# Attention with a lag of four steps between exponentials and products, and scaling moved ahead of the last products

### Which function is being tuned?

```python
q = x @ W_q.T + b_q
k = x @ W_k.T + b_k
v = x @ W_v.T + b_v
z = (1.0 / math.sqrt(512)) * (q @ k.T)
spare_z = z * adj
spare_z = jnp.where(spare_z == 0.0, -10000.0, spare_z)
attn = jax.nn.softmax(spare_z, axis=1)
x = _layernorm(x + jax.nn.relu(attn @ v), axis=-1)
```

### What was edited?

Four things are changed. (1) The products of a pair ran 3 steps behind its exponentials; now each runs 4 behind, or less where the ring of 6 transposed blocks would be full (`min` in PRODUCT_STEP); the stages behind the products move one step later too, and G is made in step 2 and taken in steps 3 and 5 where it was 1, 2 and 4. (2) `take_out` added the product and the shares and then scaled the sum, two operations for each tile once all products of the pair were there. Now `scale_shares` scales the shares and adds the bias as soon as the row sums are known, and `take_out` is one operation (the product scaled, plus that), which for the even tile waits only up to product 12. (3) In the last pair the products of items 10 and 13 come last (both of the odd tile), where 10 came before S4, so that the even tile's last product, 12, ends sooner. (4) During pair 0 the next G is made in step 8 and taken in 9 and 11. GpSimd's building of T1 to T4 waits for the first 20 tiles of V where it waited for all 26.

```diff
--- before.py
+++ after.py
@@ -64,13 +64,22 @@
     FACTOR_STEP = [step for step, at in enumerate(FACTORS_AT) for _ in at]
     NF = len(FACTORS)
 
-    LAG_F, LAG_E, LAG_V = 1, STEPS, STEPS + 3
-    LAG_S, LAG_N = 2 * STEPS, LAG_V + STEPS
-    LAG_U = LAG_V + FACTOR_STEP[FACTORS.index("S2")] + 1
-    LAST_STEP = LAG_N + COUNT
-    G_STEP, G_TAKE_STEPS = 1, (2, 4)
     RING, STAGES, PT_RING = 4, 4, 6
     LEAD_A = RING - 1
+    LAG_F, LAG_E, LAG_P = 1, STEPS, 4
+
+
+    FACTOR_STEP_ON = FACTOR_STEP + [STEPS + step for step in FACTOR_STEP[:PT_RING]]
+    PRODUCT_STEP = [min(FACTOR_STEP[k] + LAG_P, FACTOR_STEP_ON[k + PT_RING]) for k in range(NF)]
+    LAG_S, LAG_N = 2 * STEPS, STEPS + PRODUCT_STEP[-1] + 1
+    LAG_U = STEPS + PRODUCT_STEP[FACTORS.index("S2")] + 1
+    LAST_STEP = LAG_N + COUNT
+    G_STEP, G_TAKES = 2, (1, 3)
+
+
+    ORDER = list(range(NF))
+    LAST_ORDER = [k for k in range(NF) if FACTORS[k] not in (10, 13)] + [FACTORS.index(10), FACTORS.index(13)]
+    G_STEPS = [8] + [G_STEP] * (PAIRS - 1)
     assert TILES % 2 == 0 and BLOCKS % 2 == 1 and D == BLK and chunks[-1] == 2
 
 
@@ -239,6 +248,23 @@
             if not known(s):
                 return []
             return [p * NF + k for k in range(NF) if FACTOR_STEP[k] == j]
+
+        def order_of(p):
+            return LAST_ORDER if p == PAIRS - 1 else ORDER
+
+        def products_at(s):
+
+            found = []
+            for p in range(max(0, (s - 3 * STEPS) // STEPS), min(PAIRS, s // STEPS)):
+                order = order_of(p)
+                at = [max(PRODUCT_STEP[k] for k in order[:i + 1]) for i in range(NF)]
+                found += [p * NF + k for k, step in zip(order, at) if (p + 1) * STEPS + step == s]
+            return found
+
+        def multiplied_by(f):
+
+            p, k = divmod(f, NF)
+            return p * NF + order_of(p).index(k) + 1
 
         def factor_of(f):
             p, k = divmod(f, NF)
@@ -368,7 +394,7 @@
 
                 sp.wait_ge(p_low, f + 1)
                 if f >= PT_RING:
-                    sp.wait_ge(multiplied, f + 1 - PT_RING)
+                    sp.wait_ge(multiplied, multiplied_by(f - PT_RING))
                 else:
                     sp.wait_ge(t_built, 16)
                 sp.dma_start(pT_of(f).rearrange("p h c r -> p (h c) r"), stage_of(f).rearrange("p h n -> p (h n)"),
@@ -410,7 +436,7 @@
 
             pool.wait_ge(a_product, KD)
             pool.wait_ge(r_dot, TILES)
-            pool.wait_ge(v_low, TILES)
+            pool.wait_ge(v_low, second.stop)
             f_1, f_3, f_2, f_4 = full
             nc.gpsimd.tensor_tensor(f_1, B11[:, :, 0, :], B11[:, :, 1, :], ALU.add).then_inc(t_built, 1)
             nc.gpsimd.tensor_tensor(f_3, B12[:, :, 0, :], B12[:, :, 1, :], ALU.add).then_inc(t_built, 1)
@@ -566,7 +592,7 @@
 
             def copy_sum_1(p):
 
-                act.wait_ge(multiplied, factor_index(p, "S2") + 1)
+                act.wait_ge(multiplied, multiplied_by(factor_index(p, "S2")))
                 wait(act, stored[0], 16 * p)
                 copy(y[0][:, left], sum_1).then_inc(sum_1_copied, 1)
 
@@ -580,8 +606,8 @@
                 if known(s):
                     scale_adj(s)
                 p, j = divmod(s, STEPS)
-                if j in G_TAKE_STEPS and p + 1 < PAIRS:
-                    take_g(p + 1, G_TAKE_STEPS.index(j))
+                if p + 1 < PAIRS and j - G_STEPS[p] in G_TAKES:
+                    take_g(p + 1, G_TAKES.index(j - G_STEPS[p]))
                 if known(s - LAG_E):
                     exponentials(s - LAG_E)
                 for f in factors_at(s - LAG_E):
@@ -769,22 +795,27 @@
                 dve.wait_ge(total_ready, t + 1)
                 nc.vector.reciprocal(inverse[odd][:, :], total[odd][:, :]).then_inc(inverse_ready, 1)
 
-            def take_out(p, odd):
+            def scale_shares(p, odd):
 
                 t = 2 * p + odd
                 dve.wait_ge(inverse_ready, t + 1)
-                dve.wait_ge(multiplied, (p + 1) * NF)
                 dve.wait_ge(shares_added, 4 * (p + 1))
-                nc.vector.tensor_tensor(y[odd][:, :], o_bank[odd][:, :], y[odd][:, :], ALU.add).then_inc(out_taken, 1)
-                dve.wait_ge(out_taken, t + 1)
                 if t == 0:
                     dve.wait_ge(bv_loaded, 16)
                 nc.vector.scalar_tensor_tensor(out=y[odd][:, :], in0=y[odd][:, :], scalar=inverse[odd][:, :],
-                                               in1=bv_rows[:, :], op0=ALU.mult, op1=ALU.add).then_inc(out_scaled, 1)
+                                               in1=bv_rows[:, :], op0=ALU.mult, op1=ALU.add).then_inc(shares_scaled, 1)
+
+            def take_out(p, odd):
+
+                t = 2 * p + odd
+                dve.wait_ge(multiplied, multiplied_by(factor_index(p, (12, 13)[odd])))
+                dve.wait_ge(shares_scaled, t + 1)
+                nc.vector.scalar_tensor_tensor(out=y[odd][:, :], in0=o_bank[odd][:, :], scalar=inverse[odd][:, :],
+                                               in1=y[odd][:, :], op0=ALU.mult, op1=ALU.add).then_inc(out_taken, 1)
 
             def add_residual(p, odd):
                 t = 2 * p + odd
-                dve.wait_ge(out_scaled, t + 1)
+                dve.wait_ge(out_taken, t + 1)
                 dve.wait_ge(x_loaded[odd], ALL_X[odd] + 16 * p + 16 * len(pieces(t)))
                 nc.vector.scalar_tensor_tensor(out=y[odd][:, :], in0=y[odd][:, :], scalar=0.0, in1=x_in[odd][:, :],
                                                op0=ALU.max, op1=ALU.add).then_inc(resid_added, 1)
@@ -838,9 +869,10 @@
                 p, j = divmod(s - LAG_S, STEPS)
                 if j in (0, 1) and 0 <= p < PAIRS:
                     sum_up(p, j)
+                    scale_shares(p, j)
                 p, j = divmod(s, STEPS)
-                if j - 1 in G_TAKE_STEPS and p + 1 < PAIRS:
-                    take_g(p + 1, G_TAKE_STEPS.index(j - 1))
+                if p + 1 < PAIRS and j - 1 - G_STEPS[p] in G_TAKES:
+                    take_g(p + 1, G_TAKES.index(j - 1 - G_STEPS[p]))
 
             for s in range(LAST_STEP):
                 dve_step(s)
@@ -981,9 +1013,9 @@
                 if known(s):
                     scores(s)
                 p, j = divmod(s, STEPS)
-                if j == G_STEP and p + 1 < PAIRS:
+                if p + 1 < PAIRS and j == G_STEPS[p]:
                     g_columns(p + 1)
-                for f in factors_at(s - LAG_V):
+                for f in products_at(s):
                     times_v(f)
 
             for s in range(LAST_STEP):
```

More of the change, by code:

```diff
@@ L197, in graph_attention_kernel @@
             "probs_ready", "p_high", "p_low", "multiplied", "combined"))
-        t_built, sum_1_copied, shares_added, out_scaled = (sem(n) for n in (
-            "t_built", "sum_1_copied", "shares_added", "out_scaled"))
+        t_built, sum_1_copied, shares_added, shares_scaled = (sem(n) for n in (
+            "t_built", "sum_1_copied", "shares_added", "shares_scaled"))
         pT_landed = [sem(f"pT_landed{i}") for i in range(PT_RING)]
```

### What does the profiler show before the change?

The page is one execution under the profiler, slowest core; times in us unless marked ns, Lnnn a source line. Parts: engine busy times, 40 slices in busy tenths (PEclk is TensorE's granted clock), DMA queues, the critical chain, the costliest instruction groups (busy, mean ns, idle before and its releaser), DMA issues.

```text
span 1037.7 us, 15693 instructions
## 1 busy us (share of the span) xinstructions
PE 1017.4 (98%) x5708; PEld 560.7 (54%) x5708; DVE 734.4 (71%) x1342; ACT 442.6 (43%) x1008; POOL 57.7 (6%) x49
## 2 busy tenths in 40 slices
PE   8999999999999999999999999999999999999985
PEld 4445554655645646546556556465465565554643
DVE  6883887669578497496695684974966956859664
ACT  4643346344254354353442543533534425443441
POOL 0001920000000000000000000000000000000000
PEclk9999999999999999999999999999999999999998
DMA  9871245637437348266374373482663743735562
GB/s 284 205 171 32 72 112 127 117 84 167 112 86 173 82 102 183 71 147 139 82 172 105 89 172 82 98 187 71 140 145 80 164 113 91 169 96 137 117 143 71
DMA packets 283880, 129.46 MB, mean 125 GB/s; under 512 B 248870, under 2 KB 252197, under 8 KB 283804
## 3 DMA queue, kind: packets, MB, share of 16 engines
q1 hardware_dynamic: 281168, 123.72, 51.5%
q10 hardware_dynamic: 2636, 4.75, 1.5%
HBM read 61.32 MB, written 6.81 MB: 66 GB/s over the span
## 4 chain that ended last, share of the span: by engine, by line
PE 93%; DVE 3%; DMA 2%; issue 1%; SPq 1%; ACT 0%; POOL 0%; POOLq 0%; DVEq 0%
PE bank L853 18%; PE bank L854 18%; PE bank L855 18%; PE bank L971 13%; PE bank L970 13%; PE bank L969 13%; DVE probs L712 1%; DMA pT<-stage 1%; DVE probs L708 1%; DMA T<-in_x_dram 1%; DMA adj_ring<-in_adj_dram 0%; DVE G L693 0%; DVE y L778 0%; DVE stage L730 0%; DVE row_stats L792 0%
## 5 line engine op out<-in xcount | busy, mean ns | idle before, releaser
L853 PE MATMUL bank<-xT,G 128*128 128x512 f16 (+1 forms) x728 | 264.9, 364 | 1.5 <-DVE probs L708 1.4
L854 PE MATMUL bank<-xT,G 128*128 128x512 f16 (+1 forms) x728 | 264.8, 364 | 0.0
L855 PE MATMUL bank<-xT,G 128*128 128x512 f16 (+1 forms) x728 | 264.8, 364 | 0.0
L969 PE MATMUL bank<-V,pT 128*128 128x512 f16 (+1 forms) x676 | 234.6, 347 | 3.2 <-DMA pT<-stage 2.3
L971 PE MATMUL bank<-V,pT 128*128 128x512 f16 (+1 forms) x676 | 234.8, 347 | 0.0
L970 PE MATMUL bank<-V,pT 128*128 128x512 f16 (+1 forms) x676 | 234.8, 347 | 0.0
L708 DVE SCALAR_TENSOR_TENSOR probs<-bank,r_all,adj_ring 128x512 f32<-128x512 f32 (+1 forms) x182 | 128.8, 708 | 114.4 <-PE bank L855 114.0
L730 DVE TENSOR_TENSOR stage<-probs,stage 128x512 f16<-128x512 f32 (+1 forms) x130 | 81.8, 630 | 74.7 <-ACT stage L442 74.6
L712 DVE SCALAR_TENSOR_TENSOR probs<-probs 128x512 f32<-128x512 f32 (+1 forms) x182 | 125.7, 691 | 6.2
L442 ACT ACTIVATE stage<-probs 128x512 f16<-128x512 f32 (+1 forms) x136 | 80.0, 588 | 117.1 <-DMA pT<-stage 114.4
L718 DVE TENSOR_REDUCE mins<-probs 128x1 f32<-128x512 f32 (+1 forms) x182 | 117.9, 648 | 6.2
(11 more groups left out here) (118 smaller groups left out, 1094.1 us busy)
## 6 DMA issues: line engine op xcount, KB each, us to landing
adj_ring<-in_adj_dram SPq DMA_DIRECT2D x150, 256.0 KB, 2.8
x_in<-in_x_dram SPq DMA_DIRECT2D x27, 256.0 KB, 3.0
out_dram<-y SPq DMA_DIRECT2D x25, 256.0 KB, 2.7
pT<-stage SPq DMA_TRANSPOSE x221, 2.8
adj_ring<-in_adj_dram SPq DMA_DIRECT2D x25, 127.5 KB, 2.9
T<-in_x_dram ACTq DMA_DIRECT2D x8, 256.0 KB, 3.0
adj_ring<-in_adj_dram SPq DMA_DIRECT2D x6, 224.0 KB, 2.5
x_in<-in_x_dram ACTq DMA_DIRECT2D x5, 256.0 KB, 2.9
```

Source lines behind the costliest of these rows:

```text
L853: nc.tensor.matmul(dst, lhs[0], rhs[0], start=(j == 0), stop=False)
L854: nc.tensor.matmul(dst, lhs[0], rhs[1], start=False, stop=False)
L855: return nc.tensor.matmul(dst, lhs[1], rhs[0], start=False, stop=(j == n - 1))
L969: nc.tensor.matmul(target, own[:, 0, i, :], values[:, i, 0, :], start=begins and i == 0, stop=False)
```

### What were the times without the change?

| | |
|---|---|
| median of 3 runs | 1041.3 us |
| profiled execution, its own time | 1039.86 us |
| its span in the profile | 1037.7 us |
| TensorE (PE) busy | 1017.4 us, 98% |
| VectorE (DVE) busy | 734.4 us, 71% |
| ScalarE (ACT) busy | 442.6 us, 43% |
| GpSimd (POOL) busy | 57.7 us, 6% |
| granted TensorE clock, whole span | 0.996 |
| last matmul's end | 1026.85 us |

### What was predicted before the run?

TensorE was taken to set the time, so only its few waits and what follows its last matmul could give: 5.0 + 2.05 = 7.0 us off 1041.3, rounded down to a gain giving 1034.8 us; range 1032 to 1038.5.

### Faster or slower?

Change in run time: -0.8%.

The changed kernel took 1032.81 us (median of 4 runs, 1032.39 to 1033.86), the kernel before 1040.93 us (4 runs). The ratio is 0.992, 95% interval 0.9903 to 0.9938: 8.1 us less. The profiled execution took 1033.86 us, with a span of 1031.7 us.

A forecast was written before the change was run, and what follows sets the result against it.

The forecast's parts named there:

- TensorE sets the time, and more lag gives nothing in the middle: Middle of the run: TensorE has no gap, 80.00 us busy of 80, so products one step later change nothing there.
- the way to the other side that was named: Fuller transpose ring delays adjacency loads, stalling scores 0.3 us in each of 13 pairs, 3 us at start: 1042 us; slower 0.03.
- The drain, 5.0 us expected: Last pair: four steps of lag and VectorE's earlier release cover the 2.3 and 0.9 us waits and the slow matmuls.
- the wait of 0.9 us: First product of the last pair waits for VectorE to free the accumulator; expected to be covered.
- the wait of 2.3 us: TensorE's longest wait, in the last pair when scores are over and products are eaten twice as fast; expected to be covered.
- the slow matmuls: Nine matmuls behind the 2.3 us wait, 0.43 us apart instead of 0.22; cost 1.85 us, expected to go.
- the cover by products: One whole and one half product more, about 3.9 us of matmul, left when the last scores end, help cover the waits.
- Behind the last matmul, 2.05 us expected: After the last matmul: one VectorE operation of about 0.73 us instead of two additions and two scalings, 2.05 us less.
- The even tile's early end: After the last matmul: brings nothing more, as the even tile's residual still stands behind the odd tile's operation.
- The first pair, booked at zero: Start: VectorE's third scores about 5 us sooner, GpSimd 10 us or more earlier but beside G; zero, plus or minus 1.5 us.
- The waits on VectorE's scores, 1.4 us: First pair: VectorE, slowed beside GpSimd's table building, paces the scores and TensorE waits 1.4 us.

### Why was the prediction right, and which of its reasons were not?

**The main cause.** Of the 8.1 us, the larger part comes from scaling the shares ahead of the last products: done alone it took the kernel before from 1040.43 to 1034.0 us, and taken out of the changed kernel it cost 5.0 us (1037.8 us). About 2.2 us of it lie behind the last matmul and 1.1 us at the last pair's first product; the rest is a shorter wait on a transposed block in the last pair. The fourth step of lag gives the rest of the drain: alone 2.7 us (1037.69 us), and taken out of the changed kernel 1.3 us (1034.13 us). The two overlap, since both heal the same wait.

**TensorE sets the time, and more lag gives nothing in the middle.** Right. Before the change TensorE was busy 80.00 us of 80 from 900 us on, and after it 60.00 us of 60; the way to the other side that was named, a full transpose ring holding back the adjacency loads and with them the scores, left no wait of TensorE in the trace.

**The drain, 5.0 us expected.** The size was right, the reason only in part. From the first scores to the last matmul the change saved 6.8 us. About 5.2 us of that lie in the last pair, counted from the start of one matmul to the start of the next: 1.1 us round the wait of 0.9 us, 2.4 us round the wait of 2.3 us, and 1.7 us in the slow matmuls behind it, which the prediction had at 1.85. The step that failed is the cover by products: one and a half products more, 3.9 us of matmul, left over when the last scores end, which were to bridge both waits, with VectorE's earlier release and its two operations fewer beside them. The products are there: with four steps of lag alone, TensorE had 12.9 us of the previous pair's products behind the last scores instead of 9.0. But VectorE waits for the last of them before it goes on, so its idle time only grew, from 3.07 to 3.93 us, and the wait of 0.9 us stayed whole. And with the lag back at three and all else as changed, the wait on item 8's transposed block was 1.1 us and no matmul was slow: of the 5.2 us only 1.4 came back. That the sum of 5.0 us came out is therefore in part luck.

What did most of it is VectorE's order. It works through its code in order, so while it waits for the previous pair's products to take them out, it makes no halves for the transposes of the last pair. Before, it was held until the pair's last product had ended, and then had two operations for each tile. These are its operations in the kernel before (start, length, line, operation, idle before it):

```profile
989.24 0.69 DVE L778 TENSOR_TENSOR y<-bank,y 128x512 f32<-128x512 f32 x1 [3.07 <-PE bank L971]
989.97 0.75 DVE L782 SCALAR_TENSOR_TENSOR y<-y,inverse,bv_rows 128x512 f32<-128x512 f32 x1
990.64 0.68 DVE L730 TENSOR_TENSOR stage<-probs,stage 128x512 f16<-128x512 f32 x1
991.24 0.68 DVE L778 TENSOR_TENSOR y<-bank,y 128x512 f32<-128x512 f32 x1
991.96 0.75 DVE L782 SCALAR_TENSOR_TENSOR y<-y,inverse,bv_rows 128x512 f32<-128x512 f32 x1
```

and with the scaling ahead alone:

```profile
990.37 0.75 DVE L813 SCALAR_TENSOR_TENSOR y<-bank,inverse,y 128x512 f32<-128x512 f32 x1 [1.03 <-PE bank L1003]
991.03 0.68 DVE L756 TENSOR_TENSOR stage<-probs,stage 128x512 f16<-128x512 f32 x1
991.66 0.75 DVE L813 SCALAR_TENSOR_TENSOR y<-bank,inverse,y 128x512 f32<-128x512 f32 x1
```

In the first the idle time ends 0.08 us behind the pair's last matmul, whose end is 989.16; in the second about 1.25 us ahead of it, since the even tile waits only for product 12 while 13, six matmuls 0.22 us apart, is still to come (its end is then about 991.62). That is 1.3 us of earlier release, and two operations fewer make another 1.4 us: about 2.8 us in all. The transpose of item 8 bears it out. The SyncE queue issued it at 1003.59 before the change, 14.4 us behind the pair's last matmul, and at 1003.29 with the scaling ahead alone, 11.7 us behind it: 2.8 us sooner. The wait of 0.9 us is VectorE's too, since the last pair's first product needs the accumulator that `take_out` empties: it was gone with the scaling ahead alone, and back in full with the scaling put back. How much of this comes from waiting for product 12 only and how much from the operation fewer was not tried apart.

The fourth step moves `take_out`, and in the SyncE queue a store and a load, one step later in the order. In the kernel before, item 8's transpose stands behind those of A12 and S1, the store and the load:

```profile
999.81 2.58 SPq L374 DMA_TRANSPOSE pT<-stage  x2
1002.45 0.58 SPq L364 DMA_DIRECT2D out_dram<-y  x1
1003.12 0.37 SPq L311 DMA_DIRECT2D x_in<-in_x_dram  x1
1003.59 3.88 SPq L374 DMA_TRANSPOSE pT<-stage  x2
```

With four steps of lag alone it stands ahead of them:

```profile
1001.12 3.88 SPq L400 DMA_TRANSPOSE pT<-stage  x2
1005.05 0.58 SPq L390 DMA_DIRECT2D out_dram<-y  x1
1005.73 0.40 SPq L337 DMA_DIRECT2D x_in<-in_x_dram  x1
```

The pair's last matmul ended at 989.09 there, so the transpose was issued 12.0 us behind it instead of 14.4, and its product started at 1005.72 with no wait over 0.1 us. About 0.9 us of these 2.4 are VectorE's, which had item 8's half ready 12.0 us behind that matmul instead of 12.9; the rest is the queue. So what the lag gives is, by these rows, a place in the order and not the products left over. No run moves `take_out`, or the store and the load, without the lag, so this stays a reading of two traces.

**The slow matmuls.** They were expected to vanish with the wait, and did, also where a wait of 1.1 us remained. The clock shows it. The stretch behind the 2.3 us wait in the kernel before (columns: length, busy of PE, PEld, DVE, ACT, POOL, granted clock, DMA share, GB/s), then the same stretch with the scaling ahead alone, where the wait was 0.8 us:

```profile
1008.00:1012.00 4.00, 3.90 (x11) 1.47 (x12) 1.39 (x2) 1.97 (x4) 0.00 (x0) 0.57 0.91 243
```

```profile
1008.00:1012.00 4.00, 3.99 (x24) 2.26 (x24) 1.39 (x2) 1.96 (x4) 0.00 (x0) 1.00 1.03 266
```

In the first the granted clock is 0.57, near the 1.2 GHz level, and 11 matmuls fit; in the second it is the 2.4 GHz level and 24 fit. Both stretches count as nearly fully busy, so the busy share hides it. The Trainium skill ("TensorE: Matmul & The Clock Gate", section "Wait — 56ns, not 53.3ns?") gives 426.7 ns from start to start at 512 columns at the lower level and 215.7 ns at the higher; the trace agrees, with 0.43 and 0.22 us. The same 4.2 us (2.3 us of wait and 1.85 us of slow matmuls) is brought down to 0.8 us by the scaling alone and to 0.3 us by the lag alone, which is why the two parts' single gains, 6.4 and 2.7 us, add to more than 8.1.

**Behind the last matmul, 2.05 us expected.** Right: 10.85 us became 8.64 us, and it is 10.78 us with the scaling put back. One operation stands between the last product and the residual instead of four. The even tile's early end gave nothing more, as said, because its residual still stands behind the odd tile's operation.

**The first pair, booked at zero.** Too low, and for the wrong part. The waits on VectorE's scores, 1.4 us, went, and 0.6 us came ahead of the first scores. The step that failed is that making G in step 8 would matter. With G back in step 2 the stretch from the first scores to the last matmul was 923.57 us, as in the changed kernel; with GpSimd's late start put back it was 924.78 us and TensorE waited 1.2 us on VectorE's scores. The reading that fits is that it counts for how long VectorE's scores run beside GpSimd: the first scores start at 99.5 us and the table building now ends at 124.9 us, where they started at 96.4 us and it ended at 135.1 us. The price is that VectorE's first G falls into it and takes 1.31 us instead of 0.69. Two rows of VectorE in the kernel before, one beside GpSimd's work and one behind it:

```profile
134.55 1.12 DVE L712 SCALAR_TENSOR_TENSOR probs<-probs 128x512 f32<-128x512 f32 x1
...
137.08 0.69 DVE L712 SCALAR_TENSOR_TENSOR probs<-probs 128x512 f32<-128x512 f32 x1
```

The net 0.6 us of the early start (1.2 less 0.6) is read from traces; the medians (1032.81 and 1033.03 us) are too close to show it.

**The number.** 1034.8 us was predicted, with 1032 to 1038.5, and 1032.81 us measured, 8.1 us of gain for 6.5. The sum had been 7.0 and was rounded down for a drain that in fact gave all of it; by the traces the first pair gave 0.8 us net (1.4 less 0.6) that stood at zero. What the new order of the last pair is worth by itself was not tried; with the scaling put back, some of the 5.0 us lost is a wait of 0.7 us that the new order has part in, since it takes a product ahead whose block is transposed later.

### What carries over to other kernels?

When an engine runs its code in order, a wait for the end of one pair's work also holds the feeding of the next; look at what stands behind the wait in that engine's order, and free it by computing ahead all that doesn't need the awaited value and by waiting for the one product that is needed. More work left over for the busiest engine doesn't bridge a wait whose own chain starts only when that work ends. Where two parts of a change cure the same wait, undo each alone and do each alone: only the four numbers together give their weights. A short wait of TensorE can cost nearly as much again in slow matmuls behind it (1.7 us behind 2.3 here), so look at the granted clock of the stretch behind, not at the busy share.

### What did the runs show of the hardware?

Not every pause of TensorE lowered the granted clock, and its length alone doesn't tell which: behind 2.3 us it fell (0.57 over the next 4 us), behind 1.1 us and 0.8 us in the last pair it stayed at 1.00, and so it did behind a longer pause, of 2.6 us, in the loading of the changed kernel with the scaling put back. The matmul that ended that pause (start, length, line, operation, idle before it), and the 4 us behind it (columns as for the slow matmuls above):

```profile
35.47 0.39 PE L879 MATMUL bank<-probs,xT 128*128 128x512 f16 x1 [2.61 <-DMA xT<-stage]
```

```profile
35.50:39.50 4.00, 4.00 (x19) 1.84 (x20) 0.60 (x1) 1.23 (x4) 0.00 (x0) 1.00 1.25 251
```

What decides it, these runs don't show.

Beside GpSimd's work not every VectorE operation was slower. The one with both tensor inputs in SBUF (L712) took 1.12 us in about half of the cases, and up to 2.13, instead of 0.69; the one that reads the scores from a PSUM bank and the adjacency from SBUF (L708) took 0.74 us beside it and 0.75 without, and the minimum, with one input, 0.69 us in both. How much a slowed one loses is the rest of the GpSimd operation under way. Here GpSimd's first one ends at 127.50, VectorE's began at 126.93 and ends at 128.05, 0.55 us behind it:

```profile
124.94 2.56 POOL L432 TENSOR_TENSOR V<-e_all,V 128x1024 f16<-128x1024 f32 x1
126.93 1.12 DVE L712 SCALAR_TENSOR_TENSOR probs<-probs 128x512 f32<-128x512 f32 x1
127.47 2.58 POOL L432 TENSOR_TENSOR T<-e_all,T 128x1024 f16<-128x1024 f32 x1
```

In the kernel before, all 13 VectorE operations with two SBUF inputs that began during one of GpSimd's (11 of L712, two that make G) end 0.54 or 0.55 us behind its end. GpSimd waits in its turn: the like operations of V (L415 to L418) took 2.12 us where no held-back VectorE operation ran at their start, and 2.57 us where one did. The Trainium skill ("SBUF — State Buffer", "SBUF: two separate sides") says that a VectorE operation with two SBUF inputs and a GpSimd operation that reads SBUF exclude each other for a whole instruction. The trace agrees, in which operations are hit and in how much they lose.
